# Statistics of a layer norm emitted behind the apply of two tiles before

**Profile.** One profiled execution on the slowest core, in us unless ns is written; L12 is line 12 of the kernel. 1 busy time (PEld: TensorE's weight loads), 2 busy tenths in 40 slices (PEclk: granted clock), 3 DMA queues, 4 the chain that ended last, 5 costly groups with the idle time before them and its releaser, 6 DMA issues.

```text
span 1181.7 us, 13703 instructions; the slowest of 8 cores (1171.6 to 1181.7 us)
## 1 busy us (share of the span) xinstructions
PE 768.4 (65%) x3636; PEld 260.5 (22%) x3672; DVE 559.9 (47%) x1179; ACT 422.2 (36%) x667; POOL 174.6 (15%) x136
## 2 busy tenths in 40 slices
PE   0111166697777686686686787886672788898874
PEld 0000032242122131131131131221210223222221
DVE  4545424235736537447446445364442445434442
ACT  0010110006465675664666576566663000000000
POOL 2212220004303104013023300000000111102010
PEclk9999997799597798795797696688677888767778
DMA  4121160404203103012022000000005113020201
GB/s 97 54 71 54 53 72 1 54 18 108 89 1 72 36 1 80 28 19 90 0 37 81 10 1 1 1 1 1 1 1 108 37 40 113 31 83 36 90 36 72
DMA packets 39393, 52.51 MB, mean 44 GB/s; under 512 B 21782, under 2 KB 23830, under 8 KB 39192
## 3 DMA queue, kind: packets, MB, share of 16 engines
q1 hardware_dynamic: 16856, 36.95, 9.9%
q0 software_dynamic: 22464, 14.68, 7.5%
HBM read 51.63 MB, written 8.39 MB: 51 GB/s over the span
## 4 chain that ended last, share of the span: by engine, by line
PE 47%; DVE 11%; ACT 11%; issue 9%; DMA 7%; another core or an unknown queue 5%; DVEq 4%; POOL 3%; ACTq 0%; SPq 0%; POOLq 0%
PE qk L377 9%; ACT PTb L636 8%; PE psW L886 7%; PE pv L691 6%; PE stP L610 6%; PE psF L953 5%; DMA xrot<-x 5%; DVE PTb L668 4%; PE pr L706 4%; POOL sqscr L218 3%; PE qk L485 3%; DVEq L409 2%; DVE stat L220 2%; PE qk L413 1%
## 5 line engine op out<-in xcount | busy, mean ns | idle before, releaser
L636 ACT ACTIVATE PTb<-stP,negCS 128x1024 bf16<-128x1024 f32 x224 | 244.8, 1110 | 215.1 <-PE stP L616 213.3
L663 DVE TENSOR_TENSOR PTb<-PTb,decayS 128x512 bf16<-128x512 bf16 (+1 forms) x320 | 138.9, 434 | 273.1 <-ACT PTb L636 213.3
L691 PE MATMUL pv<-PTb,V 128*64 128x512 bf16 (+1 forms) x320 | 141.6, 443 | 112.4 <-DVE PTb L668 103.0
L610 PE MATMUL stP<-QTs,KTs 64*128 64x512 bf16 (+1 forms) x320 | 139.0, 435 | 36.0 <-ACT PTb L636 35.3
L699 PE MATMUL pv<-PTb,V 128*64 128x512 bf16 (+1 forms) x320 | 146.2, 457 | 0.0
L712 PE MATMUL pr<-PTb,ones 128*64 128x512 bf16 (+1 forms) x320 | 141.9, 445 | 0.0
L706 PE MATMUL pr<-PTb,ones 128*64 128x512 bf16 (+1 forms) x320 | 141.6, 444 | 0.0
L668 DVE TENSOR_TENSOR PTb<-PTb,decayS 128x512 bf16<-128x512 bf16 (+1 forms) x320 | 139.6, 436 | 1.0 <-issue 0.2
L616 PE MATMUL stP<-QTs,KTs 64*128 64x512 bf16 (+1 forms) x320 | 139.7, 437 | 0.0
L242 ACT ACTIVATE stat<-stat 128x1 f32<-128x1 f32 x32 | 6.5, 203 | 360.9 <-DVEq L237 360.8
L300 PE MATMUL psT<-identS,xnrot 128*128 128x128 bf16 x128 | 16.2, 306 | 145.2 <-DVEq L260 145.2
(11 more groups left out here) (95 smaller groups left out, 994.5 us busy)
## 6 DMA issues: line engine op xcount, KB each, us to landing
xrot<-x SPq DMA_DIRECT2D x28, 512.0 KB, 3.8
g1b<-g1rep SPq DMA_DIRECT2D x32, 256.0 KB, 2.6
g2b<-g2rep SPq DMA_DIRECT2D x32, 256.0 KB, 3.0
out<-outbuf SPq DMA_DIRECT2D x4, 1024.0 KB, 5.0
out<-outbuf POOLq DMA_DIRECT2D x4, 1024.0 KB, 4.4
xrot<-x POOLq DMA_DIRECT2D x4, 512.0 KB, 4.0
Wqp<-wq POOLq DMA_DIRECT2D x8, 256.0 KB, 5.4
Wkp<-wk POOLq DMA_DIRECT2D x8, 256.0 KB, 5.9
```

The source lines that it names most:

```text
L610: P.emit("tensor", lambda t, j=j, pi=pi, mt=mt, c=c, no=no: t.matmul(stP[j][:, no:512], KTs[0:64, pi * SEQ + mt * 128:pi * SEQ + (mt + 1) ...
L636: s.activation(PTb[:, slot * 1024:(slot + 1) * 1024], stP[j][:, 0:1024], AF.Exp, bias=negCS[:, pi:pi + 1]),
L663: P.emit("vector", lambda v, slot=slot, off=off, no=no: v.tensor_mul(PTb[:, slot * 1024 + no:slot * 1024 + 512], PTb[:, slot * 1024 + no:s ...
L691: t.matmul(pv[0:64, no:512], V[:, mt * 1024 + h0 * 64:mt * 1024 + h0 * 64 + 64], PTb[:, slot * 1024 + no:slot * 1024 + 512], start=(mt == ...
```

**Timings so far.**

| | us |
|---|---|
| time, median of 2 runs | 1186.38 (1186.33 to 1186.42) |
| the profiled execution's own time | 1183.27 |
| its span on the slowest core | 1181.7 |
| spans of the 8 cores | 1171.6 to 1181.7 |
| busy: TensorE, VectorE, ScalarE, GpSimd | 768.4, 559.9, 422.2, 174.6 |

**Computes.**

```python
x = x + attn(layernorm(x))      # causal, power-law decay mask, Wq Wk Wv Wo
x = x + ffn(layernorm(x))       # complex product, its weights built from small factors
def layernorm(x, eps=1e-5):
    m = mean(x, -1); v = var(x, -1)
    return (x - m) / sqrt(v + eps)
```

**Patch.** In the loop of the first stage, the load stays at the head of iteration i. The statistics of tile i, and the two ScalarE operations for tile i-1, are emitted at the end of the iteration, behind the apply, the transposes, the copy and the mask step of tile i-2. They stood ahead of these before. The helpers, the slots and the waits are the same.

```diff
             ds_x = {}
+            xsems = {}
             for i in range(NT + 2):
                 if i < NT:
...
                     ds_x[i] = xsem.v
-                    lnst[i] = emit_ln_stats(
-                        i, xrot[:, sl3:sl3 + 1024], [(xsem, ds_x[i])])
-                if 1 <= i and i - 1 < NT:
-                    lnrs[i - 1] = emit_ln_lnact(i - 1, lnst[i - 1])
+                    xsems[i] = xsem
                 if 2 <= i and i - 2 < NT:
                     t = i - 2
...
                     psT_free[t % 2] = (vE, xe)
                     if t in (2, 5, 8, 11):
                         mask_step((2, 5, 8, 11).index(t))
+                if 1 <= i and i - 1 < NT:
+                    lnrs[i - 1] = emit_ln_lnact(i - 1, lnst[i - 1])
+                if i < NT:
+                    lnst[i] = emit_ln_stats(
+                        i, xrot[:, (i % 3) * 1024:(i % 3) * 1024 + 1024],
+                        [(xsems[i], ds_x[i])])
```

**Effect.** Run time went down by 1.7%.

| | before | after |
|---|---|---|
| median time, us | 1188.03 (10 runs) | 1168.84 (11 runs) |
| ratio, 95% interval | | 0.9827 (0.9803 to 0.9851) |
| profiled execution's own time, us | 1183.27 | 1170.78 |
| its span on the slowest core, us | 1181.7 | 1169.1 |
| start of the last copy of the first stage, median of the 8 cores, us | 161.2 | 142.0 |

The medians take in every execution, one of 10 and two of 11 in a slower state of the chip, while the ratio goes by the others alone, whose means are 1188.4 and 1167.8 us. So the kernel became 19.2 us faster by the medians (1188.03 - 1168.84) and 20.6 us by the means behind the ratio, 1.7%. The last copy of the first stage starts 19.2 us earlier (161.2 - 142.0, one profiled execution each). Within the interval of the ratio, then, the whole difference arises in the first stage, and nothing of it is lost behind.

A forecast was written before the change was run, and what follows sets the result against it. It took the first stage to be bound by a load round trip per tile, then by VectorE's chain plus a held addition; the last copy ends 21 us earlier, so 1186.4 - 21 = 1165 us, range 1152 to 1174.

The forecast's parts named there:

- Main cause of the gain: First stage: each tile is one 9.0 us round trip; with statistics moved behind apply and copy, VectorE's 6.3 us chain remains.
- The pay-back: First stage: GpSimd's square of the next tile stretches the last small addition, costing 1.2 us a tile, making 7.5 us.
- The way to be slower: TensorE's average granted clock falls from 0.82 to 0.79; some 28 us come back, about 1193 us; chance of slower 0.02.
- The terms of the sum: First stage: first apply, 14 periods, mask steps and last two tiles, ending the last copy near 141 us against 162.1.
- the first apply: Start of the first stage: the first apply moves from 28.9 to 25.5 us.
- The 14 periods: First stage: 14 tile periods of 7.5 us are 105 us, less 1.2 for the last statistics.
- the mask steps: First stage: mask steps, now fully on VectorE's chain, add 2.7 + 2 x 1.4 = 5.5 us.
- the last period: End of the 14 periods: the last statistics have no square behind them, so 1.2 us less is counted.
- The wait for the square in the kernel before: First stage before the change: VectorE's wait for GpSimd's square, about another 1.0 us of each 9.0 us tile.

**Why the prediction was right.**

It forecast 1165 us, in 1152 to 1174, most likely within 2%; the kernel took 1168.84 us (ratio 0.9827), 19.2 us less than before. The cause is that VectorE no longer waits for each tile's load and square: 38.4 us of such waits shrank to 5.4 us, and 16.7 us of that went back into additions that GpSimd's square now holds up.

**Main cause of the gain: right, and shown.** The forecast was that each tile was one round trip. The kernel before loaded a tile only after the apply of three tiles earlier, and put the statistics that read this tile ahead of the next apply. Apply, load, statistics, apply was thus one serial chain of at least 9.0 us a tile. In the changed kernel the load has a whole period, and the chain is VectorE's own work of 7.57 us. Two runs show that the load's distance does this and not the order: the old order with a fourth slot took 1166.71 us (0.9827), and the new order with the load asked for one apply later took 1188.83 us (1.001).

**The pay-back: right, and shown.** The forecast was that the square of the next tile would run beside the last small addition of this one and stretch it from 0.16 to 1.37 us in every tile. The changed kernel has 21.6 us in 16 such additions. With each tile's square made to wait for the apply ahead of it, the additions were short (all but the first) and the kernel took 1146.68 us, a ratio of 0.9665. That the addition had not been waiting for its own inputs is shown too: written in a form with one tensor input, it took 0.21 us beside the same square, and the kernel 1159.43 us. So without this hold the change would have been worth about 38 to 41 us, and not 19 to 21. Whoever had added up only the waits removed would have forecast a gain clear over 2%.

The Trainium skill, in "SBUF — State Buffer", section "SBUF: two separate sides", says that VectorE and GpSimd share a pair of ports as "an exclusive lock, not a bandwidth split", for VectorE operations with two SBUF inputs or in a 2-port mode. The traces agree in the main: the addition ends with the square (65.79 and 65.77 us). The hold is not quite whole: where the addition has one tensor input, the apply begins with 0.87 us of the square still to run and is only 0.61 us longer (1.42 against 0.81). Whether the apply runs in a 2-port mode, no run here shows.

**The way to be slower, a lower TensorE clock behind a shorter idle time: not seen.** The forecast put it at 0.79. The granted clock by die (median of its cores) was 0.822 and 0.823 before and 0.813 and 0.827 after. Over all cores of the executions behind the ratios it was 0.822 before and 0.821 after. In the kernel whose squares wait for the apply, which reaches the projections 38 us earlier, it was 0.817; leaving out 38 us at 1.00 would by itself bring 0.822 down to 0.816 (an estimate from these numbers).

**The terms of the sum.** On the profiled core the first apply was put at 25.5 us and starts at 25.27. The 14 periods were put at 109.3 us with the mask steps (105 - 1.2 + 5.5) and took 112.06 (from 25.27 to 137.33): the one term that was mis-sized, by 2.8 us. It falls into four parts:

- 0.3 us in the seven plain periods. The steady one is 7.57 us and not 7.5, as apply to the end of the copy takes 3.0 us (58.48 to 61.48) and not 2.9.
- 0.7 us in the two periods with a long mask step. Their operations have the forecast durations (1.42, 1.43 and 2.68 us), but the periods are 10.72 and 10.45 us, 6.0 us more than plain ones of about 7.6, where 5.5 had been added.
- 1.4 us in the four periods (7.72 to 8.06 us) in which GpSimd issues the load of x itself. In three of them its square begins later behind the reduction than in the steady part, and the addition is held for 1.51 to 1.85 us instead of 1.37. The trace shows GpSimd idle for 3.56 to 3.63 us between such a load and the square; why, no run tests. The lines are those of the longest period:

```profile
124.34 0.59 POOL L280 DMA_DIRECT2D xrot<-x  x1 [2.03 <-DVEq L260]
...
128.49 1.88 POOL L218 TENSOR_TENSOR sqscr<-xrot 128x1024 f32<-128x1024 f32 x1 [3.56 <-DVE stat L230]
128.54 1.85 DVE L234 TENSOR_TENSOR stat<-stat 128x1 f32<-128x1 f32 x1
```

- 0.4 us in the last period (6.68 us and not 6.3), whose apply took 1.12 us beside GpSimd's loads of weights.

The last copy ended at 143.4 us on this core, forecast near 141. The wait for the square in the kernel before, given as about 1.0 us, measures 0.88 in a steady tile; the sum does not use it.

**What to carry to other kernels.**

In this kernel a ring of slots (buffers used in turn) helped only by the distance between the operation that frees a slot and the one that reads the next load. Count it in periods along the engine's order; a fourth slot, or emitting the reader later, bought the same thing here (1166.71 and 1168.84 us). When a wait is taken off an engine, look at which operations of VectorE will now run beside GpSimd: here the large square cost nothing beside reductions, PSUM copies and waits, and cost time beside a two-input operation, even of one column (1.2 us each), and beside the large apply (0.6 us each).

**What the runs showed of the hardware.**

- A VectorE operation on one column with two SBUF inputs (0.16 us alone) is held until a GpSimd square of 128x1024 float32 ends: it took 1.37 us when it began 0.54 us into the square, and 1.85 us when it began 0.05 us into it. One-column operations with one tensor input keep 0.14 to 0.21 us beside the same square. The copy from PSUM keeps 0.69 us beside it. So does the reduction its 1.22 us, as in the steady part of the kernel before, where the reduction begins at 71.07 us and the square is:

```profile
71.17 1.89 POOL L218 TENSOR_TENSOR sqscr<-xrot 128x1024 f32<-128x1024 f32 x1 [7.11 <-DMA xrot<-x]
```

- The large apply (one tensor input, float32 to bf16, in SBUF, 0.81 us alone) is held too, but ends 0.55 us after the square. It took 1.42 us when it began with 0.87 us of the square to run, and 2.04 us when it began with 1.49 us to run.
- The hold works in the other direction. In the timeline of the kernel before, the square takes 1.88 to 1.89 us elsewhere, but 2.84 us where it began under a mask step with one tensor input (L181), and 2.58 us where it began under one with two (L191). So a large operation with one tensor input can hold GpSimd as well:

```profile
51.79 1.43 DVE L181 TENSOR_SCALAR B<-B 128x2432 f32<-128x2432 f32 x1
52.12 2.84 POOL L218 TENSOR_TENSOR sqscr<-xrot 128x1024 f32<-128x1024 f32 x1 [7.21 <-DMA xrot<-x]
...
106.17 2.68 DVE L191 SCALAR_TENSOR_TENSOR B<-B 128x2432 f32<-128x2432 f32 x1
108.03 2.58 POOL L218 TENSOR_TENSOR sqscr<-xrot 128x1024 f32<-128x1024 f32 x1 [7.57 <-DMA xrot<-x]
```

- Held time is counted as busy: VectorE shows 579.2 us after and 557.5 us with the square behind the apply, for the same work.
